# Turning an adjacency matrix by VectorE in 32x32 blocks instead of by TensorE, in a graph-attention layer

## What was changed

`adj` is loaded in 32x32 blocks, eight transfers for a piece instead of one, so that block (i, j) of a 128-key tile already lies on the partitions of its keys' group; VectorE's transpose, which turns each 32x32 block in place, then gives `adjT`. ScalarE adds 1e-6 to a loaded piece in place, every fourth block. The transposes no longer pass through TensorE or the rotating PSUM banks, whose order is counted anew. In the prologue the raw scores alternate between the two halves of PSUM.

```diff
+def adj_turn(j, u, last):
+
+    c, g = divmod(j, HG)
+    if u % 2 or last and c == NC - 1:
+        return None
+    return c + 1, g * (KT // 2) + u // 2
+
+
+def adj_eps(j, u, last):
+
+    c, g = divmod(j, HG)
+    if u % 4 != 3:
+        return None
+    more, piece = divmod((g * KT + u + 1) // 4, KT // 2)
+    if last and c + 1 + more >= NC:
+        return None
+    return c + 1 + more, piece
...
-        adj_nat = sb("adj_nat", [P, 2, QT, 2 * P], F32)
+        adj_nat = sb("adj_nat", [P, 2, 2, QC], F32)
...
+        def prologue_mx(n):
+            return ps[:, 4 * (n % 2):4 * (n % 2) + 4, :]
...
-                src = adj_rows[chunk_rows(c), piece * 2 * P:(piece + 1) * 2 * P]
-                sp.dma_start(adj_nat[:, piece % 2], src.rearrange("(t p) k -> p t k", p=P)
-                             ).then_inc(adj_in[piece % 2], 16)
+                for kt in (2 * piece, 2 * piece + 1):
+                    blocks = adj_rows[chunk_rows(c), kt * P:(kt + 1) * P].rearrange("(j r) (i c) -> i r j c", r=32, i=4)
+                    for i in range(4):
+                        sp.dma_start(adj_nat[i * 32:(i + 1) * 32, piece % 2, kt % 2].rearrange("r (j c) -> r j c", c=32),
+                                     blocks[i]).then_inc(adj_in[piece % 2], 16)
...
-            for piece in range(2, KT // 2 + 1):
-                sp.wait_ge(adjt_mm, 2 * piece - 2)
+            for piece in range(2, KT // 2 + 2):
+                sp.wait_ge(adjt_cp, 2 * piece - 2)
                 load_adj(piece // (KT // 2), piece % (KT // 2))
...
-                        if step % 4 == 0:
-                            piece = step // 4 + 1
+                        if step % 4 == 3:
+                            piece = step // 4 + 2
                             cc, k = c + 1 + piece // (KT // 2), piece % (KT // 2)
                             if not (last and cc >= NC):
-                                sp.wait_ge(adjt_mm, (NC * b + cc) * KT + 2 * k - 2)
+                                sp.wait_ge(adjt_cp, (NC * b + c + 1) * KT + 2 * piece - 2)
                                 load_adj(NC * b + cc, k)
...
-                elif kind == "adj_t":
-                    kt = item[2]
-                    if kt % 2 == 0:
-                        pe.wait_ge(adj_in[kt // 2 % 2], 16 * ((NC * b + k) * (KT // 4) + kt // 4 + 1))
-                    for t in range(QT):
-                        mm = nc.tensor.transpose(bank[:, t * P:(t + 1) * P],
-                                                 adj_nat[:, kt // 2 % 2, t, (kt % 2) * P:(kt % 2 + 1) * P],
-                                                 ident[:, :])
-                    mm.then_inc(adjt_mm, 1)
...
+            units = [(0, p) for p in range(MAXP)] + [(1, p) for p in range(2 * NW - MAX_AT)]
+            for n, (k, p) in enumerate(units):
+                if n >= 2:
+                    pe.wait_ge(max_red, n - 1)
+                max_group(0, k, p, prologue_mx(n))
...
-            def adjacency_out(item, bank, b):
-                cc, kt = item[1], item[2]
-                if kt == 0 and cc > 0:
-                    act.wait_ge(mul_a, LEAD + NBLK * b + 2 * HG * NW * (cc - 1))
-                    act.wait_ge(mul_b, LEAD + 2 * (NBLK * b + 2 * HG * NW * (cc - 1)))
-                act.wait_ge(adjt_mm, (NC * b + cc) * KT + kt + 1)
-                nc.scalar.activation(adjT[:, cc % 2, kt, :], bank, ACT.Copy, bias=ADJ_EPS).then_inc(adjt_cp, 1)
+            def add_eps(b, cc, piece):
+                act.wait_ge(adj_in[piece % 2], 128 * ((NC * b + cc) * (KT // 4) + piece // 2 + 1))
+                part = adj_nat[:, piece % 2].rearrange("p k q -> p (k q)")
+                nc.scalar.activation(part, part, ACT.Copy, bias=ADJ_EPS).then_inc(eps_done, 1)
...
+            def turn_adj(b, cc, kt):
+
+                dve.wait_ge(eps_done, (NC * b + cc) * (KT // 2) + kt // 2 + 1)
+                if kt == 0 and cc > 0:
+                    dve.wait_ge(mul_a, LEAD + NBLK * b + 2 * HG * NW * (cc - 1))
+                    dve.wait_ge(mul_b, LEAD + 2 * (NBLK * b + 2 * HG * NW * (cc - 1)))
+                nc.vector.transpose(adjT[:, cc % 2, kt, :], adj_nat[:, kt // 2 % 2, kt % 2, :]).then_inc(adjt_cp, 1)
...
+                    kt = adj_turn(j, u, last)
+                    if kt:
+                        turn_adj(b, *kt)
                     if unit:
-                        max_out(b, *unit)
+                        max_out(b, *unit, mx_ps)
```

More of the change, by code:

```diff
@@ L79, in extra_items @@
     items = []
-    if u % 2 == 0 and not (last and c == NC - 1):
-        items.append(("adj_t", c + 1, g * (KT // 2) + u // 2))
     if g == 0 and PROJ_AT <= u < PROJ_AT + QT and not (first and c == 0):
@@ L100, in tail_items, with prologue_ring_items @@
     return [("proj", NC - 1, t) for t in range(QT)]
[L103 to L108, removed]
+def prologue_ring_items():
+    return [("max_t", 0)] + [("s", i, x) for i in range(LB) for x in range(4)]
 RING = 3
@@ L115, in ring_items, with body_items @@
     return [item for item in items if item[0] not in ("max", "pvd")]
+def body_items(first, last):
+    return ring_items([item for i in range(NBLK) for item in block_items(i, first, last)])
 def body_ring(first, last):
[L120 to L125, removed]
+    start = (len(body_items(False, False)) - len(body_items(first, False))) % RING
+    used = body_items(first, last)
     if last:
@@ L133, in prologue_ring, with ring_before @@
     start = body_ring(True, False)[("s", LB, 0)]
-    used = ring_items(prologue_items())
+    used = prologue_ring_items()
     return {item: (start + n - len(used)) % RING for n, item in enumerate(used)}
+def ring_before(first):
+    held = [("s", LB - 1, x) for x in range(4 - RING, 4)]
+    if first:
+        return {prologue_ring()[item]: item for item in held}
+    count = len(body_items(False, False))
+    return {(count - RING + n) % RING: item for n, item in enumerate(held)}
 def attention_layer(nc, x, adj, wq, wk, wv, wo, bo, out):
@@ L228, in attention_layer @@
         m_ready = sem("m_ready"); maxt_mm = sem("maxt_mm"); mhi = sem("mhi"); maxt_cp = sem("maxt_cp")
-        adjt_mm = sem("adjt_mm"); adjt_cp = sem("adjt_cp")
+        eps_done = sem("eps_done"); adjt_cp = sem("adjt_cp")
         proj_mm = sem("proj_mm"); y_done = sem("y_done")
@@ L267, in consumed @@
                 return maxt_cp, NPASS * b + k + 1
-            if kind == "adj_t":
-                return adjt_cp, (NC * b + k) * KT + item[2] + 1
             return y_done, LEAD + (NC * b + k) * QT + item[2] + 1
@@ L536, in _, with max_group @@
             pe.wait_ge(k_ones, 1)
-            def max_group(b, k, p):
+            def max_group(b, k, p, banks):
                 J, g = NPASS * b + k, k % HG
@@ L545, in max_group @@
                         pe.wait_ge(kn_ready[g], 32 * (b + 1 + k // NPASS))
-                if not (isinstance(J, int) and J == 0 and p == 0):
-                    pe.wait_ge(max_red, MAXP * J + p)
                 pairs = ((0, 0), (0, 1), (1, 0))
@@ L551, in max_group @@
                         rows = slice(h * HD, (h + 1) * HD)
-                        mm = nc.tensor.matmul(mx_ps[:, h, :], qnat[rows, k % 2, l, t * P:(t + 1) * P],
+                        mm = nc.tensor.matmul(banks[:, h, :], qnat[rows, k % 2, l, t * P:(t + 1) * P],
                                               knat[rows, g, r, kc * 512:(kc + 1) * 512],
@@ L592, in ring_item, with ring_run @@
                     mm.then_inc(proj_mm, 1)
-            def ring_run(item, done, banks, b):
-                if len(done) >= RING:
-                    s, value = consumed(done[len(done) - RING], b)
+            def ring_run(item, held, banks, b):
+                bank = banks[item]
+                if bank in held:
+                    s, value = consumed(held[bank], b)
                     pe.wait_ge(s, value)
[L599 to L607, removed]
+                ring_item(item, ps[:, bank, :], b)
+                held[bank] = item
+            units = [(0, p) for p in range(MAXP)] + [(1, p) for p in range(2 * NW - MAX_AT)]
[3 more added lines that the diff above has]
+                max_group(0, k, p, prologue_mx(n))
+            pe.wait_ge(max_red, len(units))
+            held = {}
+            for item in prologue_ring_items():
+                ring_run(item, held, prologue_ring(), 0)
             def attend_batch(b, first, last):
                 banks = body_ring(first, last)
-                done = [("s", LB - 1, x) for x in range(4 - RING, 4)]
+                held = ring_before(first)
                 for i in range(NBLK):
@@ L618, in attend_batch @@
                             if unit:
-                                max_group(b, *unit)
+                                pe.wait_ge(max_red, MAXP * (NPASS * b + unit[0]) + unit[1])
+                                max_group(b, *unit, mx_ps)
                         elif item[0] == "pvd":
@@ L636, in attend_batch @@
                         else:
-                            ring_run(item, done, banks, b)
```

(32 more changed lines are left out.)

## The computation

```
q, k, v = x @ Wq.T, x @ Wk.T, x @ Wv.T, split into 8 heads
scores  = q k^T / sqrt(32) + log(adj + 1e-6)          # for each head
out     = softmax(scores) @ v, heads joined, @ Wo.T + bo
return layernorm(x + out)                             # over the last axis, eps 1e-5
```

## Baseline

| | before |
|---|---|
| median of 3 runs | 4541.77 us (4535.45 to 4542.17) |
| profiled execution, its own time | 4536.35 us |
| profiled execution, span | 4534.3 us |
| TensorE busy | 4441.4 us (98%) |
| GpSimd busy | 3857.9 us (85%) |
| VectorE busy | 3322.0 us (73%) |
| ScalarE busy | 2722.6 us (60%) |
| time of the DMA queue's packets, share of 16 engines | 30.1% |
| mean granted TensorE clock | 0.988 |
| chain that ended last, TensorE's share | 96% |

### Its profile

How to read it: one execution, slowest core, us unless ns; L and a number is a source line. 1 busy time by engine, 2 the same in 40 slices (tenths; PEclk the granted TensorE clock), 3 DMA queues, 4 the chain that set the end, 5 groups by cost and what they waited for, 6 DMA issues and landing times.

```text
span 4534.3 us, 90197 instructions
## 1 busy us (share of the span) xinstructions
PE 4441.4 (98%) x29008; PEld 1390.7 (31%) x29008; DVE 3322.0 (73%) x3075; ACT 2722.6 (60%) x5061; POOL 3857.9 (85%) x2217
## 2 busy tenths in 40 slices
PE   8988999999999999999999999999999999999997
PEld 5642222222222222222222222222222222222221
DVE  5556777777777777777777777777777777777772
ACT  3324666666666666666666666666666666666664
POOL 1006999999999999989998999999999999999997
PEclk9988999999999999999999999999999999999999
DMA  6783122422224212331225222332224222341210
GB/s 210 241 235 71 53 67 67 103 73 68 58 83 93 68 58 72 90 87 58 59 76 109 65 62 68 95 78 58 62 73 113 65 61 63 91 90 58 67 42 24
DMA packets 496551, 377.92 MB, mean 83 GB/s; under 512 B 197968, under 2 KB 469456, under 8 KB 496080
## 3 DMA queue, kind: packets, MB, share of 16 engines
q1 hardware_dynamic: 496080, 371.98, 30.1%
HBM read 286.39 MB, written 67.63 MB: 78 GB/s over the span
## 4 chain that ended last, share of the span: by engine, by line
PE 96%; POOL 1%; DVE 1%; issue 1%; ACT 0%; DMA 0%; SPq 0%; ACTq 0%; POOLq 0%; DVEq 0%
PE ps L632 41%; PE ps L566 24%; PE ps L552 17%; PE ps L508 6%; PE ps L581 5%; PE ps L590 2%; DVE mpart L791 1%; POOL pw L901 1%; PE ps L499 1%; POOL pw L905 0%; PE ps L575 0%; ACT pw L699 0%; DMA adjT<-in_L_gnn_Wo 0%; PE ps L488 0%; POOL attnT L913 0%
## 5 line engine op out<-in xcount | busy, mean ns | idle before, releaser
L791 DVE TENSOR_REDUCE mpart<-ps 128x4 f32<-128x2048 f32 x1024 | 2348.2, 2293 | 936.7 <-PE ps L552 935.2
L901 POOL TENSOR_TENSOR pw<-pw,adjT 128x1024 f32<-128x1024 f32 x1024 | 2417.3, 2361 | 649.1 <-ACT pw L699 630.4
L699 ACT ACTIVATE pw<-ps 128x512 f32<-128x512 f32 x3072 | 1716.4, 595 | 1341.1 <-PE ps L566 1332.4
L632 PE MATMUL ps<-pw,vmain 128*33 128x512 f32 x8192 | 1962.9, 600 | 5.3 <-POOL pw L901 4.8
L566 PE MATMUL ps<-qst,kmain 98*128 98x512 f16 x4096 | 1334.1, 385 | 13.4 <-issue 7.8
L905 POOL TENSOR_TENSOR pw<-pw,adjT 128x512 f32<-128x512 f32 x1024 | 1304.6, 1274 | 0.0
L552 PE MATMUL ps<-knat,qnat 32*128 32x512 f16 x12288 | 859.8, 382 | 31.9 <-DVE mpart L791 30.2
L784 DVE TENSOR_TENSOR pw<-ps,adjT 128x512 f32<-128x512 f32 x1024 | 698.6, 682 | 71.7 <-ACT ps L694 71.7
L632 PEld LDWEIGHTS ps<-pw,vmain 128*33 128x33 f32 x8192 | 389.8, 110 | 1033.0 <-issue 904.6
L566 PEld LDWEIGHTS ps<-qst,kmain 98*128 98x128 f16 x4096 | 285.1, 97 | 1317.0 <-issue 1264.1
L694 ACT ACTIVATE ps<-ps 128x512 f32<-128x512 f32 x1024 | 610.5, 596 | 57.1 <-PE ps L566 57.1
(11 more groups left out here) (40 smaller groups left out, 721.2 us busy)
## 6 DMA issues: line engine op xcount, KB each, us to landing
adj_nat<-in_adj SPq DMA_DIRECT2D x256, 512.0 KB, 4.0
qk_parts<-adjT SPq DMA_DIRECT2D x128, 256.0 KB, 2.5
qst<-qk_parts SPq DMA_DIRECT2D x192, 128.0 KB, 2.9
kmain<-qk_parts SPq DMA_DIRECT2D x48, 512.0 KB, 9.7
adjT<-in_x SPq DMA_DIRECT2D x32, 512.0 KB, 4.5
v_rows<-adjT SPq DMA_DIRECT2D x32, 512.0 KB, 3.2
knat<-qk_parts SPq DMA_DIRECT2D x32, 512.0 KB, 4.3
qnat<-qk_parts SPq DMA_DIRECT2D x128, 128.0 KB, 3.0
```

The costliest lines, as they stand in the source:

```text
L632: mm = nc.tensor.matmul(pvd[h * 64:h * 64 + VW, :], vmain[:, g, 2 * w + x // 2, 2 * s + h, :], pw[:, i % RB, x, :], start=(w == 0 and x < ...
L699: nc.scalar.activation(pw[:, i % RB, x, :], bank, ACT.Exp, scale=SCALE).then_inc(exp_b, 1)
L791: nc.vector.tensor_reduce(mpart[:, k % 2, :, t, kc], mx_ps, AX_X, ALU.max).then_inc(max_red, 1)
L901: nc.gpsimd.tensor_tensor(slot[:, 0:2], slot[:, 0:2], adjT[:, c % 2, 2 * w, :].unsqueeze(1).to_broadcast([P, 2, QC]), ALU.mult).then_inc(m ...
```

## Timing with the edit

Change in run time: -4.4%.

The changed kernel takes 4341.33 us (median of 4 runs, 4340.47 to 4345.77) against 4541.78 us before: a ratio of 0.9563, with a 95% interval from 0.9551 to 0.9575, or 200 us less.

The account below looks back on a forecast made before the run. It took TensorE to bound the attention stage (busy all but 2%, 96% of the chain), with GpSimd close behind. Sum: 4542 - 225 + 20 - 10, plus some 0 to 60 us of waits: 4335 us, between 4285 and 4440.

Parts of the forecast that it names:

- The size of what is removed, 225 us: Attention stage: TensorE blocks last 3.68 us without adjacency transposes, 4.12 with; 0.44 us a set, 512 sets, about 225 us.
- 10 to 30 us of waits for GpSimd: Attention stage: GpSimd's two multiplications need 3.63 us of a 3.68 us block, so waits for it lose 10 to 30 us.
- The turn fits into VectorE's idle time: Attention stage: VectorE's transpose of a 512-column piece, estimated at 0.6 to 0.7 us, fits into idle time before reductions.
- The idle time named: VectorE's idle time ahead of each reduction in the attention stage, given as 1.17 us.
- The loads in packets of 128 bytes: 0 to 60 us: Adjacency loads: a piece lands in about 10 us, within four blocks; queueing with short softmax transfers may cost 0 to 60 us.
- The prologue gives 5 to 20 us: Prologue, where raw scores and their reduction alternate: may give back 5 to 20 us, if its loads keep up.
- The strongest way to no gain: GpSimd stands still during VectorE's turns, or late pieces stall VectorE and ScalarE; 0.6 us for 512 turns is 307 us.
- The 4590 us given for this way: Kernel time forecast if 512 turns each cost 0.6 us, 307 us in all, on a nearly full GpSimd.
- The sum: Whole kernel: 4542 - 225 + 20 - 10, with some 0 to 60 us of waits, gives 4335 us.
- The 20 us set aside for GpSimd: The +20 in the sum, from the 10 to 30 us expected lost in TensorE's waits for GpSimd.

## Afterwards

### Why the prediction was right, and which of its steps was not

**Main cause.** TensorE bounds the attention stage, and its transposes of the adjacency lay in its order, 0.44 us for each set of four (a block of 4.12 us against one of 3.68). 496 of the 512 sets lie in that stage: 218 us. With the change those blocks last 3.68 us too, and the stage is 188 us shorter: 218 us less 29 and 8 in two kinds of block that grew, and 7 us more at the ends of batches. That TensorE's order is the larger cause was shown by the kernel before with three of each four transposes left out and all else kept: 4428 us, 114 us less. Taking out the last of the four, with the rotating bank that a set used and ScalarE's copy out of it, and with the prologue's gain, brings the other 86 us. The last transpose is worth about 0.11 x 496 = 55 us by the same measure and the prologue 7.5; some 24 us are then left, by subtraction and not by a run of its own, for the bank and the copy and for the ends of batches, less what the grown blocks take.

**The size of what is removed, 225 us.** Nearly right. It counted all 512 sets, but 16 lie in the prologue, where TensorE waited for VectorE anyway; for 496 it is 218 us.

**What takes some of it back: 10 to 30 us of waits for GpSimd.** This step failed: right size, wrong engine. 29 us are lost in one block of each pass, that with the small transpose of the maxima, which grew by 0.49 us in the first pass of a chunk and by 0.46 in the second. TensorE waits there for VectorE: last raw scores, reduction (2.29 us), a second reduction (0.22), then a multiplication (0.69) whose bank the transpose takes. Before, the set of transposes behind those raw scores filled that time, so what its removal gave, 0.44 us, was lost again here. With all adjacency work taken out of the stage the wait is still 0.45 us, so it comes with the removal and not from VectorE's new work. Moving the transpose behind the raw scores of its block took the time to 4325 us, 16 us less. GpSimd holds only 1% of the chain, although it is busy for 89% of the span: without a gap its two multiplications come round every 3.54 us, against 3.68 for a block. A product with v comes two blocks after its scores, and that lead may have taken up what is uneven; no run tested it.

**The turn fits into VectorE's idle time.** Right but for one block of a chunk. The idle time named, 1.17 us ahead of each reduction, was one row; the mean was 0.91 us (936.7 us over 1024 reductions). The turn takes 0.69 us (estimated at 0.6 to 0.7), ended 0.17 us before the raw scores came in a block near 2570 us, and VectorE's waiting for raw scores is 417 us with the turns and 744 us without. Leaving turns, additions and loads out of the attention stage gave 4339 us, within the spread of the changed kernel's 4341. But in the first block of a second pass VectorE comes late from the layer norm's statistics, and there the turn holds up the reduction and with it TensorE: 3.89 us against 3.68 with the work left out, 8 us in all, which the prediction didn't have.

**The loads in packets of 128 bytes: 0 to 60 us.** They cost 4 us at most: with rows of 1 KB the kernel took 4338 us. A piece has four blocks, 14.7 us, to land, and the softmax's short transfers have about as long.

**The prologue gives 5 to 20 us.** It gave 7.5. The second set of banks is worth 22 us (with one set the kernel took 4364 us), but about 12 to 15 us of it go to a new wait: VectorE's turns stand in its order ahead of the reductions, and the first one waits 9 us for ScalarE's addition, which waits for the last stores of the stage before. With the old loads, in rows of 1 KB, that wait was 4.9 us and the first product with v came 6.5 us sooner, so part of it is the small packets.

**The strongest way to no gain: GpSimd stands still during the turns.** It doesn't. Its large multiplication takes 2376 ns with the turns and 2382 without. The Trainium skill says on its page "SBUF — State Buffer", section "SBUF: two separate sides", that VectorE and GpSimd share a pair of ports as an exclusive lock, held by a VectorE operation in a two-port mode or with two inputs from SBUF, and that whichever of the two starts first has it for its whole instruction while the other fully blocks. By that rule a turn that took the lock would hold GpSimd for up to 0.69 us in every second block; the trace shows no such time, so here the turn didn't hold GpSimd up. The 4590 us given for this way doesn't follow from its own terms either: 4542 - 225 + 307 is 4624.

**The sum.** It came out within 7 us, in part by luck. Without waits for the loads its terms give 4327 us (4542 - 225 + 20 - 10), and the forecast of 4335 took 8 us of the 0 to 60 allowed for them. The 20 us set aside for GpSimd stood in for 37 us of waits for VectorE; the 7 us at the ends of batches, which no term had, made up for part of the rest.

### What to carry to other kernels

When work leaves the engine that bounds a stage, price it by the distance between two blocks with and without it, not by its busy time: 0.44 us a set and 218 us here, against 317 us of busy time. Then ask, block by block, which other chain becomes the last one there: the loss was not spread over the nearly full engine, but sat for the most part in the one block per pass where the removed work had covered another engine's latency. Work may go to an engine that waits in every block at little price, if it stands in the order ahead of what that engine waits for and its input comes early; in a block to which that engine comes late out of other work the same order has a price (8 us here).

### What the runs showed of the hardware that was not expected

- Small packets were cheap. The queue's packets went from 496,080 to 1,442,256 for the same 372 MB, and their time from 30.1% of 4534 us on each of 16 engines to 41.8% of 4339 us, 1365 to 1814 us: 449 us x 16 / 946,176 = 7.6 ns for each packet more. Against the changed kernel with rows of 1 KB (30.8% of 4338 us) it is 8.1 ns. The Trainium skill's page "DMA: Bandwidth & Descriptors", section "Why small descriptors are slow (HBM only)", gives a fixed cost for each packet as one cause; the traces agree in that each packet more took time, and here that hardly touched the end.
- GpSimd's multiplication of 1024 columns slowed from 2361 to 2376 ns and of 512 from 1274 to 1290 ns. It was 2382 ns without the turns and 2383 with the old loads, so neither is the cause; in the kernel with one of four transposes, whose blocks are longer, it was 2364. What the cause is was not found.
